# Graph layers: snapshots of edge counts stored four at a time, and their windows loaded by three queues

### What does this kernel compute?

```python
# L1: attention over 6 relations for each node, then a mean
agg = zeros((6, N, 256)).at[edge_types, dst].add(transformed[edge_types, src])
scores = einsum('nrhd,nshd->nhrs', q, k) / sqrt(hd);  probs = softmax(scores)
...
# L2
x2 = norm * (h @ W.T + b)
agg = segment_sum(x2[src], dst, num_segments=3125);   out = agg * norm
...
# L3, with self loops
out = segment_sum(dinv[src] * dinv[dst] * (x @ W)[src], dst, N) + b
out = leaky_relu(out, negative_slope=0.2)
x = x + out
```

### Which lines change?

`AS` goes from 2 to 4, so that a store carries four snapshots and the ring holds 16 instead of 8. The larger ring takes its room from the spare part of the windows: `KEPT` goes from 11 to 10. In the node sums window `w` is loaded by queue `w % 3` (SyncE, ScalarE, GpSimd), where it was `w % 2`. GpSimd's loads count on semaphores `gathered` of their own, eight in a ring, and VectorE waits for both before it takes a piece. In L3 the add of `y` to `x` moves from GpSimd to VectorE, and the ring of `y` goes from 3 to 2.

```diff
-AS = 2
+AS = 4
...
-    banks, y_ring = 4, 3
+    banks, y_ring, queues = 4, 2, 3
...
+    def windows_of_queue(k, which):
+        return [w for w in windows_in(k) if w % queues == which]
...
         def fetch(engine, k, which):
             if k >= marks:
                 engine.wait_ge(taken, k - marks + 2)
-            for w in windows_in(k):
-                if w % 2 == which:
-                    row = engine.value_load(env.last_visit[0:1, w:w + 1], min_val=0, max_val=AV - 1)
-                    engine.dma_start(seen[:, w % WINDOW_SLOTS, :], env.counts[:, ds(row, 1), :].rearrange(
-                        "p o c -> p (o c)")).then_inc(landed[k % marks], 16)
+            for w in windows_of_queue(k, which):
+                row = engine.value_load(env.last_visit[0:1, w:w + 1], min_val=0, max_val=AV - 1)
+                engine.dma_start(seen[:, w % WINDOW_SLOTS, :], env.counts[:, ds(row, 1), :].rearrange(
+                    "p o c -> p (o c)")).then_inc(landed[k % marks], 16)
+
+        def fetch_by_pool(pool, k):
+            if k >= RING:
+                pool.wait_ge(taken, max(k - RING + 1, k - marks + 2))
+            for w in windows_of_queue(k, 2):
+                row = pool.value_load(env.last_visit[0:1, w:w + 1], min_val=0, max_val=AV - 1)
+                pool.dma_start(seen[:, w % WINDOW_SLOTS, :], env.counts[:, ds(row, 1), :].rearrange(
+                    "p o c -> p (o c)")).then_inc(env.gathered[k % RING], 16)
...
                 def take(k):
-                    v.wait_ge(landed[k % marks], 16 * sum(len(windows_in(j)) for j in range(k % marks, k + 1, marks)))
+                    v.wait_ge(landed[k % marks], 16 * sum(len(windows_of_queue(j, 0)) + len(windows_of_queue(j, 1))
+                                                          for j in range(k % marks, k + 1, marks)))
+                    v.wait_ge(env.gathered[k % RING], pool_base[k % RING] + 16 * sum(
+                        len(windows_of_queue(j, 2)) for j in range(k % RING, k + 1, RING)))
...
                     v.scalar_tensor_tensor(out=mine, in0=mine, scalar=0.2, in1=mine, op0=ALU.mult, op1=ALU.max).then_inc(bent, 1)
+                    v.wait_ge(bent, i + 1)
+                    v.tensor_tensor(env.x[:, i, :], env.x[:, i, :], mine, ALU.add).then_inc(updated, 1)
...
             @block.gpsimd
             def _(pool):
-                if kind == "L3":
-                    for i in range(T):
-                        pool.wait_ge(bent, i + 1)
-                        pool.tensor_tensor(env.x[:, i, :], env.x[:, i, :], y[:, i % y_ring, :], ALU.add).then_inc(updated, 1)
+                for k in range(n_pieces):
+                    fetch_by_pool(pool, k)
...
-KEPT = 11
+KEPT = 10
```

More of the change, by code:

```diff
@@ L2593, in node_sum_phase @@
     marks = WINDOW_SLOTS // PIECE
+    pool_base = list(env.gathered_base)
     def windows_in(k):
         return range(k * PIECE, min((k + 1) * PIECE, AN))
+    def windows_of_queue(k, which):
+        return [w for w in windows_in(k) if w % queues == which]
     def pieces_in(b):
@@ L2613, in node_sum_phase @@
         landed = [ph.sem() for _ in range(marks)]
-        bias_landed, taken, summed, added, whole, scaled, bent, updated = [ph.sem() for _ in range(8)]
+        bias_landed, taken, summed, added, scaled, bent, updated = [ph.sem() for _ in range(7)]
         def fetch(engine, k, which):
@@ L2695, in _ @@
             def _(pool):
-                if kind == "L3":
-                    for i in range(T):
-                        pool.wait_ge(bent, i + 1)
-                        pool.tensor_tensor(env.x[:, i, :], env.x[:, i, :], y[:, i % y_ring, :], ALU.add).then_inc(updated, 1)
+                for k in range(n_pieces):
+                    fetch_by_pool(pool, k)
+                for s in range(RING):
+                    env.gathered_base[s] += 16 * sum(len(windows_of_queue(j, 2)) for j in range(s, n_pieces, RING))
             @block.tensor
```

### Where does the old version spend its time?

One profiled execution on the slowest core, in us unless ns is written; L12 is line 12 of the kernel. 1 busy time (PEld: TensorE's weight loads), 2 busy tenths in 40 slices (PEclk: granted clock), 3 DMA queues, 4 the chain that ended last, 5 costly groups with the idle time before them and its releaser, 6 DMA issues. The chain is left out here.

```text
span 5333.1 us, 70736 instructions
## 1 busy us (share of the span) xinstructions
PE 4243.1 (80%) x21077; PEld 3314.5 (62%) x21077; DVE 2529.8 (47%) x4641; ACT 1374.2 (26%) x3178; POOL 1522.0 (29%) x1456
## 2 busy tenths in 40 slices
PE   5899974655635777899999877997687999978888
PEld 2565553434534555687888766886576767757765
DVE  4588888887345444355555451002322322223344
ACT  0243330001221000344455323443000433410023
POOL 0477764545346776011111112113000000000001
PEclk9899897996878999999999978998899999989999
DMA  1588875430653333433333228995232100013310
GB/s 60 185 282 280 281 233 170 162 108 25 191 178 102 103 104 100 152 132 127 131 120 115 92 74 274 323 323 176 97 115 97 46 1 1 1 52 114 114 34 20
DMA packets 460073, 706.10 MB, mean 132 GB/s; under 512 B 65433, under 2 KB 378196, under 8 KB 459472
## 3 DMA queue, kind: packets, MB, share of 16 engines
q1 hardware_dynamic: 356378, 473.22, 26.4%
q0 software_dynamic: 62656, 189.33, 11.7%
q10 hardware_dynamic: 40690, 39.13, 2.2%
HBM read 506.62 MB, written 194.93 MB: 132 GB/s over the span
## 5 line engine op out<-in xcount | busy, mean ns | idle before, releaser
L2709 PE MATMUL sum_ps<-table,count 125*125 125x256 f32 x2500 | 586.4, 399 | 141.5 <-DVE count L2661 141.5
L2709 PEld LDWEIGHTS sum_ps<-table,count 125*125 125x125 f32 x2500 | 494.6, 199 | 233.2 <-DVE count L2661 152.6
L2572 PE MATMUL sum_ps<-gathered_rows,hit 128*126 x1376 | 362.1, 412 | 245.5 <-SPq L2492 166.9
L103 POOL DMA_INDIRECT rows_all<-kv_table,src_of_visit x416 | 454.1, 1092 | 225.0 <-issue 110.9
L2572 PEld LDWEIGHTS sum_ps<-gathered_rows,hit 128*126 128x126 f32 x1376 | 261.0, 199 | 346.5 <-issue 312.3
L2486 POOL DMA_INDIRECT gathered_rows<-k_table,index x392 | 384.0, 980 | 148.8 <-issue 113.6
L2661 DVE TENSOR_TENSOR count<-seen 125x1250 f32<-125x1250 f32 (+2 forms) x126 | 179.6, 1425 | 426.5 <-DMA seen<-counts 426.5
L3097 ACT ACTIVATE window_sums<-count_ps 125x250 f32<-125x250 f32 x704 | 265.0, 376 | 358.0 <-PE count_ps L2963 308.9
L2978 PE MATMUL qk_ps<-window_sums,composed 128*128 128x126 f32 (+1 forms) x2400 | 348.6, 285 | 0.0
L2978 PEld LDWEIGHTS qk_ps<-window_sums,composed 128*128 128x128 f32 x2400 | 348.0, 204 | 0.4
L2963 PE MATMUL count_ps<-window_sums 128*125 128x250 bf16 x704 | 307.4, 437 | 47.5 <-ACT window_sums L3097 43.1
(11 more groups left out here) (492 smaller groups left out, 7656.3 us busy)
## 6 DMA issues: line engine op xcount, KB each, us to landing
w<-in_L_ffn_W SPq DMA_DIRECT2D x112, 1024.0 KB
counts<-window_sums SPq DMA_DIRECT2D x352, 244.1 KB
v_kept<-rows_all SPq DMA_DIRECT2D x104, 512.0 KB
v_rows<-v_kept SPq DMA_DIRECT2D x104, 512.0 KB, 3.3
seen<-counts SPq DMA_DIRECT2D x314, 122.1 KB
seen<-counts ACTq DMA_DIRECT2D x312, 122.1 KB
w<-in_L_ffn_w SPq DMA_DIRECT2D x64, 256.0 KB
b<-in_L_ffn_b SPq DMA_DIRECT2D x88, 128.0 KB
```

The source lines that it names most:

```text
L103: pool.indirect_dma_start(env.ring[:, k % KEPT_RING, i, :], None, env.kv_table, bass.IndirectOffsetOnAxis(env.src_of_visit[:, k * VB + i:k ...
L2572: mm = pe.matmul(sum_ps[0:rows, k % banks, 0:D], hit[:, g % (lead + 1), i * chunks + c, :], gather.rows[:, ds(first[i] + c, 1), :].rearran ...
L2709: mm = pe.matmul(sum_ps[0:P, i % banks, 0:D], count[:, b % 2, t, half * P:(half + 1) * P], env.table[:, t, :], start=t == 0, stop=t == T - 1)
```

### How long did it take before?

| what | value |
|---|---|
| time, median of 3 | 5316.93 us (5314.06 to 5323.18) |
| the profiled execution | 5334.94 us, its span 5333.1 us |
| whole span: TensorE, VectorE, ScalarE, GpSimd busy | 80%, 47%, 26%, 29% |
| relation attention, 2210 to 3030 us | TensorE busy 772.56 of 820 us, granted clock 0.98, DMA engines 0.36 busy |
| L2 node sum, 3900 to 4000 us | TensorE 86.54, VectorE 29.59, ScalarE 0, GpSimd 0 us busy of 100; granted clock 0.97, DMA 0.34, 115 GB/s |
| L3 node sum, 4860 to 4960 us | TensorE 82.89, VectorE 34.86, ScalarE 0, GpSimd 4.35 us busy of 100; granted clock 0.93, DMA 0.34, 114 GB/s |
| stores of counts | 352, 244.1 KB each, from SyncE's queue |
| loads of counts | 314 on SyncE's queue and 312 on ScalarE's, 122.1 KB each, for both sums |
| add of x and y on GpSimd (L3) | 25, 725 ns each |
| an indirect gather of 128 rows issued by GpSimd, elsewhere | 1092 ns |

### Did it help?

The edit saved 3.0% of the run time.

The kernel after takes 5161.57 us (median of 8, 5156.49 to 5172.78) against 5320.66 us before (median of 8, 5314.06 to 5330.11): the ratio is 0.9702, with a 95% interval of 0.969 to 0.9713, 159 us less. That is just under the low end of the range, 5165, and 44 us under the predicted 5205.

A forecast was written before the change was run, and what follows sets the result against it. The prediction took load issue on two sequencers to bound the node sums, with TensorE the limit once a third queue loads. Of 5317 us it took 85 + 12 + 25 - 4 = 118, giving 5199, held back to 5205; range 5165 to 5275.

The forecast's parts named there:

- The main cause: Node sums: two queues take 27 us a block against TensorE's 24.5; a third removes 85 of 94 us of waits.
- The step that failed: Node sums: TensorE was taken to need 24.5 us a block, with no gain priced for faster matrix products.
- A premise that was wrong: Node sum loads: issue on two sequencers, 2.17 us a load, is the limit; three queues bring a block in 18 us.
- the deeper ring: Relation attention: the ring holds sixteen counts, not eight; with fewer, larger stores it was to save 25 of 43 us.
- The start of each sum: First wait of each node sum: the third queue saves about 6 us of each, 12 us together.
- The stores: Relation attention: half as many stores, twice as large, and sixteen counts in the ring save 25 of TensorE's 43.1 us waits.
- the longer spill: One more group of windows spilled and brought back, 756 KB more each way, priced at 4 us lost.
- The rival: Node sums: GpSimd delivers a dynamic load only every 5 us or so, giving about 5600 us; slower had chance 0.05.
- The add moved to VectorE: 25 adds of under 1 us each lie beside the matrix products, with VectorE a third busy; no cost priced.
- held back 6: Whole kernel: forecast 5205 us, not 5199, because GpSimd writes its own descriptors and all three loads must land before a take.

### Why was the prediction right in direction and too small in size?

The forecast was 5205 us, range 5165 to 5275; measured were 5161.57, from 5320.66 before.

**The main cause, which holds.** Before, the two queues that load the counts set the pace of both node sums, and TensorE waited in the middle of them. With the three queues alone (stores of two snapshots kept) the kernel took 5192.21 us against 5318.19, 126 of the 159 us of the whole change. The prediction priced the idle time inside the sums at 85 of 94 us; the traces show 92 us of it gone. The other large part of the gain is faster matrix products, which the prediction did not have.

**The step that failed: the clock, a term of 41 us put at nothing.** The prediction took 24.5 us as what TensorE needs for a block of two tiles, from one block in the trace, and so had no gain from the products themselves. That block had been entered after a wait of 5.73 us. At a granted clock of 1.00 throughout a block takes 21.85 us; after a wait of 6.37 us in which the clock fell to 0.50, the next one took 23.85. After a wait of 3.25 us, in which the clock stayed at 1.00, it took 21.85 us as well. Over both sums the same products were busy 586 us before, at a mean clock of 0.93, and 545 us after, at 0.99. Two runs show that waiting is what made them slow. With the waits of the kernel before filled by products that nobody reads, the clock rose to 0.98 and the sum's own products fell to 280 us a sum, while the kernel stayed as it was (ratio 1.001, 0.9993 to 1.0026), since the loads still set the pace. With 24 pauses of 5.2 us put into the kernel after, the products rose to 300 us a sum at a clock of 0.90, and the kernel took 197 us more, 55 of them in slower products and not in the pauses. The Trainium skill, TensorE: Matmul & The Clock Gate, "What's actually happening", says that the array's clock is either 1.2 or 2.4 GHz, that the low one is the default and that activity lifts it; the traces agree, with 0.50 in idle time and just after it, and 1.00 in the unbroken stretches. So removing such a wait of an engine that then becomes the limit gives back the wait and the slow start behind it.

**A premise that was wrong, and nearly cost the gain: what limits the loads.** The prediction read 2.17 us a load as the time of its issue on the sequencer, because the DMA engines were only 0.34 busy, and gave three queues 1.5 times the rate of two, 18 us a block. With ten of 25 tiles of each product left out, so that the loads alone set the pace, three queues brought 140 to 144 GB/s against 114 with two, 1.23 to 1.26 times, 22 us a block, and the kernel took 5139.49 us, 22 less than the kernel after. The cost of an issue is not the limit. In the first 19 us of a sum of the kernel before, when nothing is queued yet, the issues take a median of 299 and 512 ns, and the rate is 104 and then the same 114 GB/s as later (tile view of the loads, 3761 to 3780 us, ns min/median/max; then two stretches):

```profile
L2622 SPq DMA_DIRECT2D seen<-counts x13: 297/299/1578, 3761.3 to 3779.9; - x13
...
L2622 ACTq DMA_DIRECT2D seen<-counts x12: 507/512/1158, 3761.3 to 3778.3; - x12
...
3762.00:3770.00 8.00, 0.00 (x0) 0.00 (x0) 0.48 (x2) 0.00 (x0) 0.00 (x0) 0.57 0.31 104
3770.00:3780.00 10.00, 0.00 (x0) 0.00 (x0) 2.50 (x2) 0.00 (x0) 0.00 (x0) 0.50 0.34 114
```

Later the issues only become as long as the queue makes them wait. The limit is that these loads use five of the 16 DMA engines. That is read from the trace's records of single DMA packets (start, duration, size and queue; they do not name the engine):

- With two queues every load is 125 packets of 1000 B and five of 4 B. From 3800 to 4000 us of the kernel before never fewer than five packets are in flight, and 93% of the time five or six. A busy share of 0.34 of 16 engines is 5.4 engines: these are full, and the rest is idle.
- Both queues share the same five; two sets of their own would show ten packets in flight. When SyncE's queue works alone, on stores of 125 rows of 2000 B (2249 to 2273 us in the kernel before with the deeper ring), it too has five or six packets in flight for 96% of the time and moves 115 GB/s.
- It is no limit of a queue. In the expert phase of the kernel before (3400 to 3600 us), whose weight tiles have 128 rows, SyncE's queue alone moved 306 GB/s with mostly 16 or more packets in flight.
- A load issued by GpSimd is 16 packets of 5000 B, 15 of 3000 B and 16 of 4 B, and with it up to 20 packets are in flight. In the run with ten tiles left out, SyncE's and ScalarE's queues moved 95 to 98 GB/s and GpSimd's 42 to 48. If the latter is spread evenly over 16 engines, five of them carry 13 to 15 of it, 110 to 111 GB/s on the five in all (an estimate from these rates), about what they carried before. So the third queue gained what it put on the other eleven engines.

The forecast came out right here because 22 us a block is just what TensorE takes at full clock, not because there was room. The Trainium skill, DMA: Bandwidth & Descriptors, "Issuing engines are not separate DMA queues", says that starting DMAs on several engines at once saves only the time to start them. By that rule the third queue would have brought nothing, as the starts were not the limit; the measured 114 and 144 GB/s decide against it for these loads of 1000 B a partition, where GpSimd's loads spread over more engines than those of the other two. Whether loads of 128 rows in place of 125 would lift the limit without a third queue was not tried.

**The start of each sum, priced at 12 us for both, gained nothing.** The first wait is 22.8 and 25.3 us after, 22.8 and 24.6 before. The third piece reaches VectorE 19.6 us after the first load (3745.59 less 3725.99) where it took 19.7 (3780.98 less 3761.32), though 174 to 185 GB/s flow in these microseconds. GpSimd issues 16 loads in its first 18 us, most of them for later pieces. By the packet records its queue then moves 101 GB/s (3727 to 3746 us), and SyncE's and ScalarE's together only 78, where they moved 110 before (3762 to 3781 us); those two carry two thirds of the first pieces. That this sharing is the reason was not tried alone.

**The stores, priced at 25 less 4 us.** With the four snapshots a store and the smaller `KEPT` alone the kernel gained 25 us (ratio 0.9952, 0.9935 to 0.9968); the traces show 29 us in the relation attention and 2 us back for the longer spill. The size was right. The prediction named the deeper ring, of sixteen snapshots, and the fewer, larger stores together; the ring was not what gained. The same ring in stores of two gained nothing (ratio 0.9999, 0.9988 to 1.0011), and ScalarE waited 53 us for stores; with stores of four it waited 5 us, and 21 us in the kernel with the whole change. Larger stores raise the rate itself: in the stretches of 4 us of this phase in which SyncE's queue only stores, it moved 114 GB/s with rows of 2000 B and 120 with rows of 4000 B (medians of the packet records). That this is the whole of the 25 us was not tried.

**The rival, a queue at GpSimd that delivers a load only every 5 us or so, fell.** GpSimd issues a load in 0.53 us, one every 1.14 us when nothing holds it, and it lands 5.0 us later (medians); it is the queue that runs ahead. The add moved to VectorE cost nothing that shows: TensorE is busy 272.65 of 274.80 us in L3's sum.

The sum as measured: 92 + 41 for the two sums, 0 for their starts, 29 - 2 for the stores, 160 us, against the 159 measured. The prediction had 85 + 0, 12 and 25 - 4, and held back 6. So the errors beside the clock nearly cancelled, by luck: 7 us too little for the waits, 6 too little for the stores and the 6 held back, against 12 too much for the starts. What is left of the miss is nearly all the clock.

### What carries over to other kernels?

When an engine waits in short gaps, read the cost of its work from a stretch in which it did not wait: here a block took 21.85 us, and 23.85 to 24.54 after a gap of about 6 us. A gain from closing such gaps is the gaps plus that difference, as long as the engine becomes the limit; while something else stays the limit, a faster clock is worth nothing. And read from the first microseconds of a burst, when nothing is queued, whether a queue is bound by its issue or by its transfers, before counting on another queue or a deeper ring: a third queue gave at most 1.26 times here, and a deeper ring nothing. When the busy share of the DMA engines holds steady well below one, ask whether a few of them are full: here 0.34 of 16 was five full engines, with five or six packets in flight all the time.

### What did the runs show of the hardware that was not expected?

- SyncE's and ScalarE's loads of 125 rows kept five packets in flight and about 114 GB/s between them, at a DMA share of 0.34, however early they were issued; with weight tiles of 128 rows SyncE's queue alone moved 306 GB/s, at a share of 0.99 for all queues. A low busy share of the DMA engines does not say that there is room. That it is the number of rows that sets how many engines work was not tried by itself.
- A third queue, from GpSimd, brought the sum to 144 GB/s at a busy share of 0.46, and slowed the others: 16 loads of SyncE's queue took 34.7 us beside one other queue and 41.2 us beside two.
- On the five engines bytes count, and hardly the number of rows. A load of 122 KB (125 rows of 1000 B) takes SyncE's queue 2.17 us because ScalarE's takes as much at the same time. A store of 244 KB (125 rows of 2000 B) takes about as long when SyncE's queue is alone: twelve in 24.64 us and in 27.31 us in the run with the deeper ring (the second stretch holds other transfers too). Both are 114 to 117 GB/s.

```profile
2249.04 24.64 SPq L2898 DMA_DIRECT2D counts<-window_sums  x12
...
2384.26 27.31 SPq L2898 DMA_DIRECT2D counts<-window_sums  x12
```
